# Attention loop over heads: two diagonals on GpSimd, a shorter selection, and new orders on ScalarE and VectorE

**Profiler page.** The page is one execution under the profiler, slowest core; times in us unless marked ns, Lnnn a source line. Parts: engine busy times, 40 slices in busy tenths (PEclk is TensorE's granted clock), DMA queues, the critical chain, the costliest instruction groups (busy, mean ns, idle before and its releaser), DMA issues.

```text
span 5228.9 us, 77599 instructions; the slowest of 8 cores (5202.0 to 5228.9 us)
## 1 busy us (share of the span) xinstructions
PE 4648.7 (89%) x26120; PEld 2258.8 (43%) x26120; DVE 2471.3 (47%) x5543; ACT 1640.2 (31%) x3483; POOL 215.6 (4%) x337
## 2 busy tenths in 40 slices
PE   4999998888888888769999999999998999799996
PEld 1444444444544544444444444344444444333332
DVE  0103504777777777751223234444238566555554
ACT  0110012666766766760002111211112111333332
POOL 0000000000000000000000000000000000000000
PEclk8999998999999999989999999999998999999998
DMA  9333242122122211127777779877548768635456
GB/s 158 62 68 76 60 97 50 31 40 40 23 40 40 39 32 32 63 56 149 160 168 202 167 195 239 213 198 184 99 100 244 157 156 181 171 87 120 95 131 219
DMA packets 155184, 606.19 MB, mean 116 GB/s; under 512 B 18480, under 2 KB 36528, under 8 KB 111664
## 3 DMA queue, kind: packets, MB, share of 16 engines
q0 software_dynamic: 39888, 272.68, 30.6%
q1 hardware_dynamic: 113760, 326.45, 19.6%
q10 hardware_dynamic: 1152, 2.10, 0.1%
HBM read 760.58 MB, written 113.25 MB: 167 GB/s over the span
## 4 chain that ended last, share of the span: by engine, by line
PE 66%; DMA 11%; DVE 10%; DVEq 6%; issue 5%; ACT 1%; another core or an unknown queue 1%; SPq 0%; POOLq 0%; POOL 0%; ACTq 0%
PE ps L1634 23%; PE ps L518 9%; PE ps L586 6%; DMA y<-vres 6%; PE ps L1701 5%; PE ps L1732 5%; PE ps L553 4%; PE ps L1680 2%; DVE sS L1032 2%; DMA wr<-w 2%; DVE dg L1064 1%; PE ps L1574 1%; PE ps L1585 1%; DVEq L1031 1%; PE ps L682 1%
## 5 line engine op out<-in xcount | busy, mean ns | idle before, releaser
L1634 PE MATMUL ps<-wr,xT 128*128 128x512 bf16 x6144 | 1402.6, 384 | 50.0 <-DMA wr<-w 26.6
L1634 PEld LDWEIGHTS ps<-wr,xT 128*128 128x128 bf16 x6144 | 604.2, 99 | 762.1 <-issue 91.0
L1701 PE MATMUL ps<-pfm,wr 128*128 128x512 bf16 x2752 | 604.8, 381 | 34.1 <-DVE act L2061 33.1
L518 PE MATMUL ps<-xall,fr 128*128 128x512 bf16 x2048 | 466.6, 390 | 69.7 <-DMA idb<-ident 35.0
L586 PE MATMUL ps<-xall,fr 128*128 128x512 bf16 x2048 | 513.9, 390 | 0.0
L885 ACT CAST pT<-ps 128x512 bf16<-128x512 f32 (+2 forms) x768 | 369.3, 515 | 312.6 <-PE ps L686 176.1
L1701 PEld LDWEIGHTS ps<-pfm,wr 128*128 128x128 bf16 x2752 | 267.3, 98 | 365.2 <-issue 53.9
L861 ACT ACTIVATE sP<-sS,fmin 128x256 bf16<-128x256 f32 (+7 forms) x256 | 319.9, 1250 | 120.9 <-DVEq L1036 120.9
L518 PEld LDWEIGHTS ps<-xall,fr 128*128 128x128 bf16 x2048 | 203.1, 100 | 320.5 <-issue 98.0
L1732 PE MATMUL ps<-act,wr 128*128 128x512 bf16 x1376 | 304.4, 384 | 15.3 <-DVE zsb L2102 12.4
L1932 DVE TENSOR_TENSOR wr<-wr,ps 128x512 bf16<-128x512 bf16 x256 | 174.4, 685 | 291.5 <-PE ps L1574 270.8
(11 more groups left out here) (175 smaller groups left out, 5051.5 us busy)
## 6 DMA issues: line engine op xcount, KB each, us to landing
wr<-w POOLq DMA_DIRECT2D x96, 1024.0 KB, 19.7
msk<-maskT SPq DMA_DIRECT2D x32, 2048.0 KB, 13.4
wr<-v POOLq DMA_DIRECT2D x51, 1024.0 KB, 10.6
y<-yst SPq DMA_DIRECT2D x144, 256.0 KB, 2.6
fr<-wq POOLq DMA_DIRECT2D x32, 1024.0 KB, 10.1
res<-y SPq DMA_DIRECT2D x128, 256.0 KB, 5.2
yb<-y SPq DMA_DIRECT2D x20, 1536.0 KB, 10.9
wr<-u POOLq DMA_DIRECT2D x20, 896.0 KB, 9.2
```

Source lines behind the costliest of these rows:

```text
L518: mm = t.matmul(self.bk[pg % 6][:, :], self.front_piece(w)[:, kc * 128:(kc + 1) * 128], self.x_cols(kc, c), start=(kc == 0), stop=(kc == K ...
L1634: mm = t.matmul(ps[:, :], self.xT[kc // 16][:, o:o + 128], self.ring[w % 8][:, kl * 512:(kl + 1) * 512], start=(kc == 0), stop=(kc == KC - 1))
L1701: mm = t.matmul(self.bk[2 * (h % 2) + gu][:, :], self.ring[w % 8][:, o:o + 128], self.pfm[:, rc * TOK + th * 512: rc * TOK + (th + 1) * 51 ...
```

**Old kernel.**

| what | value |
|---|---|
| time, median of 3 runs | 5218.85 us (5217.61 to 5699.33) |
| profiled execution | 5230.5 us, its span 5228.9 us on the slowest core (cores 5202.0 to 5228.9) |
| TensorE busy over the span | 4648.7 us (89%) |
| VectorE busy | 2471.3 us (47%) |
| ScalarE busy | 1640.2 us (31%) |
| GpSimd busy | 215.6 us (4%) |
| chain that ended last | PE 66%, DMA 11%, DVE 10%, DVEq 6%, issue 5%, ACT 1% |
| diagonals on VectorE (L1064) | 768 of 311 ns, 194.8 us, from 890.5 to 2320.3 us of the span |

**Task.**

```python
c_out = einsum(softmax(where(cmask, csim, NEG)), cv)
imp = softmax(concat([-1000, csim[..., 1:].mean(axis=2)]))[..., 1:]
sel_val, sel_idx = top_k(imp, NSEL)          # NSEL = 4
fmask_sel = sel_val > 1e-10
...
f_out = einsum(softmax(where(fmask, fsim, NEG)), fv)   # selected blocks and the own block
s_out = einsum(softmax(where(smask, ssim, NEG)), sv)   # sliding window
out = gates[..., 0:1] * c_out + gates[..., 1:2] * f_out + gates[..., 2:3] * s_out
```

**Patch.** GpSimd builds the diagonals of the compressed and the sliding branch; VectorE keeps that of the fine one, and takes the other two branches' reciprocals for a whole group in one instruction. The selection drops one pass. The sliding branch's exponentials are done in two halves, before and after the copies of a head. The rotation of queries is split in two parts around a head, the minima of the compressed branch and the diagonals change places, and TensorE's projection is cut 12 and 20 instead of 16 and 16. The three masks are waited for with the identity's semaphore.

```diff
         for u in range(NU):
-            self.pool_mask(g, u)
+            for k in range(G):
+                self.pool_diag(g, 4 * u + k)
+                if k == 0 and u + 1 < NU:
+                    self.pool_mask(g, u + 1)
...
+    def pool_diag(self, g, h):
+
+        u, k = divmod(h, 4)
+        kvh, tau = divmod(u, NT)
+        if k == 0:
+            g.wait_ge(self.s_rc, u + 1)
+        if h >= 2:
+            g.wait_ge(self.s_tb, self.tb0[h - 1])
+        o = tau * 96 + (kvh * G + k) * 3
+        for b in (0, 2):
+            c = (2 * b) + k
+            g.tensor_scalar(self.dg[h % 2][b][:, :], self.idb[:, :],
+                            self.recw[u % 2][:, c:c + 1], self.gates[:, o + b:o + b + 1],
+                            op0=ALU.mult, op1=ALU.mult).then_inc(self.s_pd, 1)
...
         if b == 0:
             t.wait_ge(self.s_p, h + 1)
+            t.wait_ge(self.s_pd, 2 * (h + 1))
...
-                q0, q1 = ((32, 32), (0, 0), (0, 16), (16, 32))[g]
+                q0, q1 = ((32, 32), (0, 0), (0, 12), (12, 32))[g]
...
             if g == 0 and u >= 1 and u - 1 + Q_AHEAD < 64:
                 self.act_qraw(s, u - 1 + Q_AHEAD)
+            if g == 3 and u + 1 < NU:
+                self.act_window(s, u + 1, 0, 2)
             if 1 <= h <= NH:
                 self.act_ptr(s, h - 1)
...
             if g == 3 and u + 1 < NU:
-                self.act_window(s, u + 1)
+                self.act_window(s, u + 1, 2, G)
...
+    def dve_qswap(self, v, qg):
...
+        v.wait_ge(self.s_qr, qg + 1)
+        v.drain()
+        v.tensor_tensor(self.rt[0:64, :], ps[64:128, :], self.sinq[64:128, sl],
+                        op=ALU.mult)
+        v.tensor_tensor(self.rt[64:128, :], ps[0:64, :], self.sinq[0:64, sl],
+                        op=ALU.mult)
+        v.drain()
+
+    def dve_qrot(self, v, qg):
...
+        v.tensor_tensor(ps[:, :], ps[:, :], self.cosq[:, sl], op=ALU.mult)
+        v.drain()
+        v.tensor_tensor(
+            self.rqb[kvh % 2][:, g * TOK + half * 512:g * TOK + (half + 1) * 512],
+            ps[:, :], self.rt[:, :], op=ALU.add).then_inc(self.s_rq, 1)
...
-        v.tensor_scalar(self.fm[:, 0:127], self.rep[:, 0:127], -1e29, 1e30,
-                        op0=ALU.is_lt, op1=ALU.mult)
-        v.drain()
+
         v.scalar_tensor_tensor(self.fm[:, 0:127], self.e[:, 0:127],
-                               self.thr[:, 0:1], self.fm[:, 0:127],
+                               self.thr[:, 0:1], self.rep[:, 0:127],
                                op0=ALU.is_gt, op1=ALU.mult)
         v.drain()
         if u >= 1:
             v.wait_ge(self.s_ma, u)
-        v.tensor_scalar(adm[:, 0:127], self.fm[:, 0:127], -1e30, None, op0=ALU.add)
+        v.tensor_scalar(adm[:, 0:127], self.fm[:, 0:127], -1e29, -1e30,
+                        op0=ALU.is_gt, op1=ALU.mult)
...
+    def dve_rec(self, v, u):
+
+        v.wait_ge(self.s_we, 4 * (u + 1))
+        if u >= 2:
+            v.wait_ge(self.s_pd, 8 * (u - 1))
+        v.reciprocal(self.recw[u % 2][:, :], self.sums[u % 3][:, 0:8])
+        v.drain().then_inc(self.s_rc, 1)
+
     def dve_diag(self, v, h):
...
         v.wait_ge(self.s_ex, h + 1)
-        v.wait_ge(self.s_we, h + 1)
-        if h >= 2:
-            v.wait_ge(self.s_tb, self.tb0[h - 1])
-        v.reciprocal(self.rec[:, :], self.sums[u % 3][:, 3 * g:3 * g + 3])
+        v.reciprocal(self.rec[h % 2][:, :], self.sums[u % 3][:, 8 + g:9 + g])
         v.drain()
         o = tau * 96 + (kvh * G + g) * 3
-        for b in range(3):
-            v.tensor_scalar(self.dg[h % 2][b][:, :], self.idb[:, :],
-                            self.rec[:, b:b + 1], self.gates[:, o + b:o + b + 1],
-                            op0=ALU.mult, op1=ALU.mult)
-        v.drain().then_inc(self.s_p, 1)
+        v.tensor_scalar(self.dg[h % 2][1][:, :], self.idb[:, :],
+                        self.rec[h % 2][:, 0:1], self.gates[:, o + 1:o + 2],
+                        op0=ALU.mult, op1=ALU.mult).then_inc(self.s_p, 1)
...
         for h in range(NH + 1):
             u, g = divmod(h, 4)
-            if h < NH:
+            rope = u - 1 + Q_AHEAD if u >= 1 and u - 1 + Q_AHEAD < 64 else None
+            if g == 0:
+                if h < NH:
+                    self.dve_fine(v, h)
+                if u + 1 < NU:
+                    self.dve_select(v, u + 1)
+                if h >= 1:
+                    self.dve_diag(v, h - 1)
+                if h < NH:
+                    self.dve_rec(v, u)
+            if g == 1:
+                self.dve_diag(v, h - 1)
                 self.dve_fine(v, h)
-            if h >= 1:
+            if g == 2:
+                if rope is not None:
+                    self.dve_qswap(v, rope)
+                self.dve_fine(v, h)
                 self.dve_diag(v, h - 1)
-            if g == 0 and u + 1 < NU:
-                self.dve_select(v, u + 1)
-            if g == 1 and u >= 1 and u - 1 + Q_AHEAD < 64:
-                self.dve_qrope(v, u - 1 + Q_AHEAD)
-            if g == 2 and u + 2 < NU:
-                self.dve_comp(v, u + 2)
-            if g == 3 and u + 1 < NU:
-                self.dve_window(v, u + 1)
+            if g == 3:
+                if rope is not None:
+                    self.dve_qrot(v, rope)
+                if u + 2 < NU:
+                    self.dve_comp(v, u + 2)
+                self.dve_fine(v, h)
+                self.dve_diag(v, h - 1)
+                if u + 1 < NU:
+                    self.dve_window(v, u + 1)
```

More of the change, by code:

```diff
@@ L135, in _declare @@
             scratch(f"y{k}", (TOK, D), F32)
+        scratch("bm_scr", (8, 128, 512))
 A0 = 16512
@@ L246, in __init__ @@
                      for k in range(3)]
-        self.rec = at("rec", [128, 3], F32, s0 + 128)
+        self.rec = [at(f"rec{k}", [128, 1], F32, s0 + 128 + 32 * k) for k in range(2)]
+        self.recw = [at(f"recw{k}", [128, 8], F32, T + 11776 + 32 * k)
+                     for k in range(2)]
         self.cmin = at("cmin", [128, 4], F32, s0 + 192)
@@ L264, in __init__ @@
         self.s_c = Sm("f_const")
-        self.s_cw = Sm("f_ident")
+        self.s_cw = Sm("f_ident_masks")
         self.s_w = [Sm(f"f_w{k}") for k in range(3)]
@@ L284, in __init__ @@
         self.s_tq = Sm("attn_tables")
-        self.s_mq = Sm("attn_masks")
+        self.s_rc = Sm("rec_ready")
         self.s_gt = Sm("gate_mm")
         self.s_gb = Sm("gate_bias")
-        self.s_ga = Sm("gate_sig")
+        self.s_pd = Sm("diag_pool")
         self.s_qg = Sm("q_mm")
@@ L416, in pool_program @@
         g.wait_ge(self.s_pg, 64)
-        g.dma_start(self.cmask[:, :], ii["cmask"][:, :]).then_inc(self.s_mq, 16)
-        g.dma_start(self.own[:, :], ii["ownmask"][:, :]).then_inc(self.s_mq, 16)
-        g.dma_start(self.smask[:, :], ii["slmask"][:, :]).then_inc(self.s_mq, 16)
+        g.dma_start(self.cmask[:, :], ii["cmask"][:, :]).then_inc(self.s_cw, 16)
+        g.dma_start(self.own[:, :], ii["ownmask"][:, :]).then_inc(self.s_cw, 16)
+        g.dma_start(self.smask[:, :], ii["slmask"][:, :]).then_inc(self.s_cw, 16)
         for k in range(Q_AHEAD // 2 + 1):
             self.pool_piece(g, "wq", k)
+        self.pool_mask(g, 0)
         for u in range(NU):
-            self.pool_mask(g, u)
+            for k in range(G):
+                self.pool_diag(g, 4 * u + k)
+                if k == 0 and u + 1 < NU:
+                    self.pool_mask(g, u + 1)
             k = (u + Q_AHEAD) // 2 + 1
@@ L765, in tensor_program @@
         t.wait_ge(self.s_re, 64)
-        t.wait_ge(self.s_mq, 48)
+        t.wait_ge(self.s_cw, 64)
         for u in range(2):
@@ L840, in act_comp @@
             s.wait_ge(self.s_p, 4 * (u - 2))
+            s.wait_ge(self.s_pd, 8 * (u - 2))
             s.wait_ge(self.s_tb, self.tb0[4 * (u - 2)])
@@ L845, in act_comp @@
                          bias=self.cmin[:, g:g + 1],
-                         accum_out=self.sums[u % 3][:, 3 * g:3 * g + 1])
+                         accum_out=self.sums[u % 3][:, g:g + 1])
         s.activation(self.e[:, :], self.imp[:, :], ACT.Exp, scale=-1.0,
@@ L862, in act_exp, with act_window @@
                      bias=self.fmin[k][:, c:c + 1],
-                     accum_out=self.sums[u % 3][:, 3 * g + 1:3 * g + 2]
+                     accum_out=self.sums[u % 3][:, 8 + g:9 + g]
                      ).then_inc(self.s_ex, 1)
-    def act_window(self, s, u):
+    def act_window(self, s, u, g0, g1):
         par = u % 2
[L868 to L871, removed]
+        if g0 == 0:
+            s.wait_ge(self.s_wm, u + 1)
+            if u >= 2:
+                s.wait_ge(self.s_tb, self.tb0[4 * (u - 1)])
+        for g in range(g0, g1):
             c = slice(g * 256, (g + 1) * 256)
@@ L874, in act_window @@
                          bias=self.wmin[:, g:g + 1],
-                         accum_out=self.sums[u % 3][:, 3 * g + 2:3 * g + 3]
+                         accum_out=self.sums[u % 3][:, 4 + g:5 + g]
                          ).then_inc(self.s_we, 1)
```

(22 more changed lines are left out.)

**Effect.** Faster: a run takes 2.5% less time than it did.

The change makes the kernel faster: it takes 5092.0 and 5095.8 us against 5217.6 to 5221.7 us, a ratio of 0.975 with a 95% interval of [0.9713, 0.9787]. In some executions the cores of one die show a visibly lower granted clock and the time is longer; such times are left out on both sides, here and in every experiment.

What follows compares the result with a forecast made beforehand. It took the loop over heads to be bound by a chain changing hands between three engines, none full. Of 80 us removed, 53 us stay after returning waits, plus 15 us from new orders: 5150 us, range 5085 to 5215 us.

Steps and rivals of the forecast that it cites:

- the sum: Loop over heads: 80 us taken off the path, 53 us after waits return, plus 15 us from the new orders.
- What bounds the loop: Loop over heads: a chain changing hands between TensorE, VectorE and ScalarE, none full; TensorE idles some 279 us.
- The diagonals, taken at 52 us on the path: VectorE in the loop: diagonals hold 5.4% of the chain, 77 us; two thirds of that go, 52 us.
- A third comes back as waits for ScalarE: Loop: about a third of 80 us returns as waits for ScalarE's exponentials and copies, leaving 53 us.
- The drain at 21 us: VectorE, between last diagonal and its signal: 3.0% of the loop's chain, 43 us, half taken as gain, 21 us.
- the new orders at 15 us: Loop: exponentials and diagonals sooner and the rotation split give perhaps 15 us more.
- The selection's step, taken at 7 us: VectorE's selection: one step of 0.23 us removed for each of 64 groups, perhaps 7 us on the path.
- The way to the other side: Later rotation or slow GpSimd diagonals hold TensorE, 2 us per group: about 5280 us; slower by over 2%, chance 0.07.

**Why the prediction was right in direction and too small.**

**What was forecast, and what came.** The prediction was 5150 us, in a range of 5085 to 5215 us; measured were 5092.0 and 5095.8 us, inside the range by 7 us. The gain is some 125 us where the sum had 68, and a gain of over 2% had been given a chance of 0.21. That the range holds the result is due to its width and not to the sum.

**The main cause.** Two of a head's three diagonals moved from VectorE to GpSimd: 70 to 74 us of the 128 us by which the loop got shorter (loop: from the first to the last of ScalarE's 64 copies of combined heads, 1414.0 us before and 1285.8 us after). It was measured three times: 1414.0 to 1342.9 us on the orders of the kernel before, 1356.2 to 1285.8 us on the new ones, and 1376.0 to 1301.9 us on VectorE's old order with the other parts, the projection's new cut included. The rest is the small parts, 38 us on the kernel before (signal without a drain, exponentials in two halves, shorter selection), and VectorE's new order with the projection's new cut, 20 us on top of them. Undone one by one in the kernel after, the parts come to 140 us (diagonals 70, drain 30, ScalarE's order 23, VectorE's 16), so they overlap in part.

**What bounds the loop: right.** The prediction had a chain that changes hands between three engines, none full, with TensorE waiting 110.7 us for the drain behind the diagonals. After, it waits 20.6 us for the one diagonal that VectorE keeps, and idles 195 us instead of 279.

**The diagonals, taken at 52 us on the path, before a third of the whole sum comes back: too small.** VectorE's busy time fell by 116 us in the loop (1044.4 to 928.6 us), as forecast, but 70 us or more of it came out at the end, also after all that came back. Two thirds of the diagonals' 5.4% of the chain was too small a measure of it.

**A third comes back as waits for ScalarE, and nothing else follows: this step failed.** Something did come back, but mostly elsewhere. TensorE's waits that fell (for the diagonals, the score passes and the window's scores) lost some 149 us together, and those that rose gained some 69 us: 32 us for VectorE's rotation, 19 us for ScalarE's copies, 15 us for VectorE's mean of the compressed scores, 3 us without a named cause. The two halves of the change show a loss too. TensorE idled 283 us of the loop before. The diagonals alone on GpSimd, with the group's reciprocal behind the selection, cut that to 220 us (63 us less), all but the diagonals to 230 us (53 us less), both together only to 195 us (88 us less): 28 of 116 us were lost. But the prediction left out TensorE's clock, which by the traces gave 42 us: the same matmuls took 1148 us before, 1138 and 1142 us in the two halves, and 1106 us after, at a granted clock of 0.95, 0.95, 0.95 and 0.98. The loop as one window, before and with the diagonals alone (both on core 1; behind the length, PE's busy us):

```profile
892.00:2323.00 1431.00, 1148.09 (x9631) 706.72 (x9630) 1043.78 (x3683) 990.62 (x2517) 80.98 (x82) 0.95 0.17 37
890.00:2248.00 1358.00, 1138.22 (x9619) 708.66 (x9617) 942.84 (x3232) 988.03 (x2516) 291.08 (x590) 0.95 0.18 39
```

The kernel before shows how. First a row of its timeline, the first transposing matmul of a group's first head:

```profile
1462.32 0.27 PE L679 MATMUL ps<-dg,pc 128*128 128x128 bf16 x1 [3.35 <-DVEq L1067]
```

Then windows of 2 us around it (behind the length, PE's busy us; the granted clock is third from the end):

```profile
1456.00:1458.00 2.00, 2.00 (x14) 1.01 (x13) 1.35 (x7) 2.00 (x9) 0.00 (x0) 1.00 0.02 4
1458.00:1460.00 2.00, 0.98 (x11) 0.48 (x9) 1.51 (x7) 0.91 (x2) 0.31 (x1) 1.00 0.00 0
1460.00:1462.00 2.00, 0.00 (x0) 0.00 (x0) 1.57 (x7) 0.81 (x2) 0.55 (x1) 0.86 0.00 0
1462.00:1464.00 2.00, 1.68 (x14) 1.43 (x15) 1.66 (x4) 0.84 (x3) 0.00 (x0) 0.50 0.00 0
...
1468.00:1470.00 2.00, 2.00 (x9) 0.88 (x8) 1.44 (x9) 1.69 (x7) 0.00 (x0) 0.50 0.03 8
1470.00:1472.00 2.00, 2.00 (x10) 0.83 (x9) 0.80 (x4) 1.69 (x8) 0.00 (x0) 0.58 0.00 0
1472.00:1474.00 2.00, 2.00 (x13) 1.08 (x11) 0.92 (x5) 0.00 (x0) 0.00 (x0) 1.00 0.00 0
```

TensorE waits 3.35 us for the diagonals of that head, its granted clock falls to 0.50 (1.2 instead of 2.4 GHz) and stays there for some 10 us, in most of which it has matmuls to do. The same place in the kernel after:

```profile
1407.00:1409.00 2.00, 0.82 (x11) 0.43 (x8) 1.56 (x5) 1.44 (x5) 1.06 (x3) 1.00 0.54 111
1409.00:1411.00 2.00, 1.01 (x10) 0.54 (x9) 1.93 (x8) 1.27 (x4) 0.65 (x2) 1.00 0.20 66
1411.00:1413.00 2.00, 2.00 (x15) 1.14 (x14) 1.55 (x11) 1.01 (x5) 0.23 (x1) 1.00 0.00 0
```

TensorE is half busy for 4 us instead of idle for 3.35, and the clock stays at 1.00. The Trainium skill, page "TensorE: Matmul & The Clock Gate", section "Part 1: The HAM clock gate", says that the array is granted either half its clock or all of it by how busy it has been; by these rows that is what happens here, 0.50 and 1.00. That shorter gaps raise the clock is read from the traces; no run held the clock and the gaps apart.

**The drain at 21 us, the new orders at 15 us: about right for the first, low for the second.** Putting the drain back into the kernel after cost 30 us of loop, putting ScalarE's order back 23 us, and VectorE's order 16 us. The selection's step, taken at 7 us, was not isolated.

**The way to the other side: named in part.** The prediction feared 2 us in each of 64 groups, from a rotation that ends one head later or from GpSimd's diagonals. The rotation does make TensorE wait, 13.5 us at the projection and 18.2 us at the compressed scores, some 0.5 us a group. GpSimd's two diagonals take 0.87 us, near the 0.8 us that were estimated from its mask spread, and in the kernel after no wait on them is among TensorE's. The danger that was real is another: the group's reciprocal, which the move needs, waits on VectorE for ScalarE's sliding exponentials. With it ahead of the selection and nothing else changed, VectorE stood still for 142 us and the loop was 50 us longer than before; behind the selection it stood still for 19 us, and the loop was 71 us shorter.

**What to carry to other kernels.**

When work moves to an idle engine, look first at what feeds it: one instruction that waits for a third engine, put at the wrong place of an in-order queue, turned 71 us of gain into 50 us of loss here. Judge a reorder together with its companions: VectorE's new order lengthened the loop by 61 us alone and shortened it by 16 us with the rest. And where TensorE's granted clock falls in the gaps, count the matmuls behind a gap too: here 88 us less of idle time came with 42 us less of matmul time, though no run isolated the second from the first.

**What the runs showed of the hardware.**

VectorE's diagonal can be held by GpSimd. Its line in the kernel after (shortest, median and longest in ns), where before no diagonal took more than 317 ns:

```profile
L1109 DVE TENSOR_SCALAR dg<-idb,rec,gates x256: 312/314/1635, 888.6 to 2183.9; 128x128 bf16<-128x128 bf16 x128
```

And one of the 15 that took over 1 us, in the timeline:

```profile
1477.26 1.45 POOL L455 CAST msk<-adm 128x1536 bf16<-128x1536 f32 x1
1477.27 1.50 DVE L1109 TENSOR_SCALAR dg<-idb,rec,gates 128x128 bf16<-128x128 bf16 x1
```

It started 0.01 us behind GpSimd's mask spread and ended 0.06 us behind it; all 15 fall on spreads of 1536 or 1792 columns. In two of them the record has VectorE start 0.12 us ahead of the spread, and it is held all the same. The Trainium skill, page "SBUF — State Buffer", section "SBUF: two separate sides", says that VectorE and GpSimd share a pair of ports as an exclusive lock, which the instruction that starts first holds to its end; the trace agrees with that in 13 of the 15; the other two go against it as recorded, but the profile's times of GpSimd are rough, so they don't decide it. The hold comes with VectorE's new order: on the cores that were read no diagonal took more than 0.51 us in any of the six kernels with the old one, and the longest took 1.4 to 1.6 us in each of the five with the new one.

VectorE's new order also has a place where it loses. The copies of combined heads of the last row tile but one stand 28.1 us behind those of the tile before it in the kernel after, and 27.4 us in the kernel before (mean of key heads 1 to 6), while the four smallest tiles gained 3 to 4 us each and the next two some 2 us. In five of the six kernels with VectorE's old order this distance is 25.4 to 27.4 us (28.6 us in the sixth, in which VectorE stands still at the reciprocal), in the five with the new one 28.1 to 31.1 us. The held diagonals don't explain it as far as the trace shows: all 15 fall into the stretches of the two tiles before. The cause stays open, and an order chosen by row tile was not tried.
